# Query-softmax attention: exponentials by bank, folds and scalings of two tiles, key/value products in halves

## The chip, the core and the metric

One core of a Trainium2 chip runs the whole program: TensorE (matrix products into PSUM), VectorE, ScalarE, GpSimd, a sync engine that issues DMAs, and 16 DMA engines. The metric is the device time of one execution in microseconds, the median of several runs.

## What is computed

The program is a stack of four cross-attentions and four feed-forward layers over `x` (32 samples of 56 queries, 128 features) and a context of 32 x 1500 x 128. The change is in the second cross-attention only. Cut to what matters:

```python
def _L1_xattn_ref(queries, keys, values, Wq, bq, Wk, bk, Wv, bv, Wo, bo):   # keys = values = ctx_1024
    q = (queries @ Wq + bq).reshape(N, L, H, D)      # N=32, L=56, H=16, D=8
    k = (keys @ Wk + bk).reshape(N, S, H, D)         # S=1500
    v = (values @ Wv + bv).reshape(N, S, H, D)
    sm = jnp.einsum('nlhd,nshd->nlhs', q, k) / math.sqrt(D)
    sm = jax.nn.softmax(sm, axis=1)                  # over the queries l, not over the keys
    attn = jnp.einsum('nlhs,nshd->nlhd', sm, v).reshape(N, L, H * D)
    return attn @ Wo + bo
```

The softmax runs over the 56 queries, so each key has its own maximum and sum, and a tile of keys is finished alone.

## The kernel before

`query_softmax_attention` (lines 645 to 892) works through 32 samples in 16 pairs (`over_pairs`: the first and the last pair are written out, the rest is a loop). A sample is 12 tiles of 125 keys (NT = 12, KT = 125). Keys lie on partitions; a tile has 16 heads x 56 queries = 896 columns, in two PSUM banks of 448. Tiles alternate between banks 0, 1 and 2, 3. For tile s of the pair (step t within the sample) the engines do this, each in its own program order, tied by semaphores:

- TensorE: four score products (L715), each 224 columns, waiting for the exponential of tile s-2 that read these banks; then the subtraction of the maxima of tile s-1, two products of 448 columns (L724, `subtract`); then what the tables `ITEM_AT` and `REST_AT` place there for the next sample; then four output products of tile s-5 (L737, `output`, LAG = 5), which put 32-row results side by side in bank 4.
- VectorE: the maximum over the queries of each head (L881), then for tile s-3 the last sum (L855), its reciprocal into PSUM bank 5 (L857) and the values times the reciprocal (L862, `vz`).
- ScalarE: one exponential of both banks of tile s-1 (L797) into a ring of six tiles `p`.
- GpSimd: two folds of each tile of exponentials, 56 queries to 28 (L837) and 28 to 14 (L840).

`Front` prepares the next sample in six items through banks 6 and 7. Items 0 to 2 are keys: a product of 500 columns (L602), a copy to fp16 (L618, `key_hi`), a product that subtracts this copy from the bank (L624, `rest`) and a copy of what is left (L630, `key_lo`). Items 3 to 5 are values: a bias product (L605), four products of 128 columns (L609) and a copy (L636). An fp32 product is recorded as two matmuls, so L602 is x2 and L609 x8. Items stand at t = 1, 3, 5 (keys) and 7, 9, 11 (values), the rests at t = 2, 4, 6. When the three keys are there, the sync engine issues 16 DMAs that stack their four groups of rows (L588), and then loads the context of the sample after the next (L699). ScalarE also makes the masked queries of the next sample (L783, four a sample). Once a sample, `leave` moves bank 4 to SBUF with four masked copies (L806), and VectorE sums and copies them into `attnT` (L870, L873).

## Time and profile before

| | us |
|---|---|
| median of 3 runs | 4422.99 (4422.18 to 4429.4) |
| the profiled execution, its time | 4424.0 |
| its span in the trace | 4422.2 |
| first scores of this stage, start | 649.05 |
| last exponential of this stage, start | 1529.92 |

Over the whole span TensorE's matmuls are busy for 85%, VectorE for 65%, ScalarE for 51% and GpSimd for 38%. In the stretch from 655 to 1515 us, which is this stage nearly whole, the shares are 87%, 86%, 66% and 75%, and the granted TensorE clock is 1.00. A share is an average: an engine's own busy time, its idle time and who ended that idle time are read from the table by lines and from the waits; what one step costs is read from the distances between starts in the timeline. In those rows `a_ntop` is the negated maxima, `a_p` the exponentials, `a_f` the folds, `a_z` the sums, `a_vz` the scaled values, `a_ks` the stacked keys, and bracketed text at the end is the engine's idle time before the instruction and what ended it.

### The profile page before, as it was taken

To read this page: it belongs to the slowest core of one execution; us is meant where nothing else is said; L and a number is where in the kernel's file an instruction comes from. 1 tells how busy PE (TensorE), PEld (TensorE's weight loads), DVE (VectorE), ACT (ScalarE), POOL (GpSimd) and SP (SyncE) were. 2 spreads that over 40 slices of the span, in tenths; PEclk is the share of its full clock that TensorE was granted. 3 is DMA by queue.
4 is the path that set the end of the run, shared out by engine and by line. 5 is a ranking of instruction groups with operands and counts; after the bars stand their busy time and mean duration, and the time that the engine had idled before them with its cause. 6 is when DMAs were issued, how large, how long until landed. Compare 5 with 4: busy or idle time off the path is not lost. (4 is left out here: it accounts for less than half of the span.)

```text
span 4422.2 us, 102249 instructions
## 1 busy us (share of the span) xinstructions
PE 3758.9 (85%) x35774; PEld 2592.0 (59%) x35774; DVE 2873.8 (65%) x5701; ACT 2265.2 (51%) x4453; POOL 1674.0 (38%) x1439
## 2 busy tenths in 40 slices
PE   6776668888888828779999999999878999999857
PEld 3554444444444417548888888888634555555546
DVE  2113438888888862368888888888637667777553
ACT  1112336666666524246666666666414666666532
POOL 0001627777777663123333333333003333333153
PEclk8887889999999959889999999999988999999879
DMA  4553133333333210252111111111213222222212
GB/s 116 140 139 106 50 74 85 83 83 83 83 83 83 64 51 27 50 183 68 67 62 67 67 67 65 64 64 59 81 73 97 71 69 77 73 76 76 84 32 52
DMA packets 223812, 342.40 MB, mean 77 GB/s; under 512 B 25987, under 2 KB 156800, under 8 KB 222882
## 3 DMA queue, kind: packets, MB, share of 16 engines
q1 hardware_dynamic: 216934, 326.46, 25.5%
q0 software_dynamic: 6720, 13.78, 1.2%
q8 instruction: 106, 1.74, 0.2%
q14 instruction: 52, 0.43, 0.0%
HBM read 210.09 MB, written 40.83 MB: 57 GB/s over the span
## 5 line engine op out<-in xcount | busy, mean ns | idle before, releaser
L1221 ACT ACTIVATE a_pThi<-psum 125x512 f16<-125x512 f32 x672 | 380.6, 601 | 430.6 <-PE psum L1102 430.6
L1785 DVE TENSOR_REDUCE a_tops<-psum 112x2 f32<-112x1000 f32 x384 | 444.2, 1196 | 173.1 <-PE psum L1552 173.1
L837 POOL TENSOR_TENSOR a_f<-a_p 125x448 f32<-125x448 f32 x384 | 435.9, 1135 | 251.4 <-ACT a_p L797 236.2
L797 ACT ACTIVATE a_p<-psum 125x896 f32<-125x896 f32 x384 | 353.1, 920 | 291.6 <-PE psum L724 289.1
L1323 DVE TENSOR_REDUCE a_tops<-psum 128x1 f32<-128x500 f32 x672 | 436.0, 679 | 100.5 <-PE psum L1089 100.4
L881 DVE TENSOR_REDUCE a_ntop<-psum 125x16 bf16<-125x896 f32 x384 | 418.4, 1090 | 103.0 <-PE psum L715 100.3
L1120 PE MATMUL psum<-a_vhi,a_pThi 125*128 125x128 f16 x2688 | 474.1, 219 | 0.4 <-DVE a_a L1304 0.4
L1120 PE MATMUL psum<-a_vhi,a_pTlo 125*128 125x128 f16 x2688 | 472.6, 219 | 0.0
L1120 PE MATMUL psum<-a_vlo,a_pThi 125*128 125x128 f16 x2688 | 472.2, 219 | 0.0
L1681 ACT ACTIVATE a_p<-psum 125x448 f32<-125x448 f32 x768 | 376.1, 541 | 163.8 <-PE psum L1589 159.2
L1089 PE MATMUL psum<-a_cThi,a_qx 128*128 128x500 f16 x1344 | 432.2, 376 | 18.6 <-issue 14.9
L1272 DVE TENSOR_TENSOR a_pTlo<-psum,a_pThi 125x512 f16<-125x512 f32 x672 | 422.8, 685 | 0.5
L1237 ACT ACTIVATE a_p<-psum,a_shift 128x1000 f32<-128x1000 f32 x448 | 393.5, 893 | 19.4 <-DVE a_shift L1333 19.4
L1102 PE MATMUL psum<-ident,a_p 128*125 128x128 f32 x2688 | 378.4, 277 | 0.0
L1102 PEld LDWEIGHTS psum<-ident,a_p 128*125 128x125 f32 x2688 | 346.0, 188 | 30.4
L715 PE MATMUL psum<-a_qx,a_ks 128*125 128x224 f16 x1536 | 229.6, 272 | 125.1 <-ACT a_p L797 86.7
L1037 POOL TENSOR_TENSOR a_cThi<-a_ctxT,ones 128x1500 f16<-128x1500 f32 x32 | 86.0, 2687 | 628.4 <-PE psum L1089 559.3
L715 PEld LDWEIGHTS psum<-a_qx,a_ks 128*125 128x125 f16 x1536 | 147.7, 136 | 280.8 <-ACT a_p L797 204.1
L1717 POOL TENSOR_TENSOR a_khi<-a_k,ones 128x500 f16<-128x500 f32 x96 | 97.9, 1020 | 518.5 <-ACT a_k L1659 518.5
L1120 PEld LDWEIGHTS psum<-a_vlo,a_pThi 125*128 125x128 f16 x2688 | 263.3, 98 | 5.0
L1120 PEld LDWEIGHTS psum<-a_vhi,a_pThi 125*128 125x128 f16 x2688 | 262.3, 98 | 0.6 <-issue 0.6
L1120 PEld LDWEIGHTS psum<-a_vhi,a_pTlo 125*128 125x128 f16 x2688 | 262.0, 97 | 0.0
(377 smaller groups left out, 8470.2 us busy)
## 6 DMA issues: line engine op xcount, KB each, us to landing
a_ctxT<-in_ctxT SPq DMA_DIRECT2D x96, 750.0 KB, 4.3
a_ks<-a_khi SPq DMA_DIRECT2D x512, 93.8 KB, 2.1
a_ks<-a_klo SPq DMA_DIRECT2D x384, 93.8 KB, 2.2
sa_ctxT<-in_ctxT SPq DMA_DIRECT2D x32, 750.0 KB, 15.1
sa_cx<-in_ctx SPq DMA_DIRECT2D x32, 750.0 KB
a_cx<-in_ctx SPq DMA_DIRECT2D x32, 750.0 KB
qx_scratch<-a_stage SPq DMA_DIRECT2D x4, 3584.0 KB, 11.6
a_qx<-qx_scratch SPq DMA_DIRECT2D x32, 448.0 KB, 3.3
```

Source lines behind the costliest of these rows:

```text
L715: return nc.tensor.matmul(out[:, g % 2 * GQ:(g % 2 + 1) * GQ], front.ks[j][:, g, t * KT:(t + 1) * KT], qx[j][:, g, :], **flags)
L837: nc.gpsimd.tensor_tensor(f28[s % 2][:], pt[:, :, 0:28], pt[:, :, 28:56], ALU.add).then_inc(half_done, 1)
L881: nc.vector.tensor_reduce(ntop[s % 2][:].rearrange("p (a h) -> p a h", a=2), psum[0:KT, 2 * (s % 2):2 * (s % 2) + 2, 0:HALF].rearrange("p ...
L1089: last = nc.tensor.matmul(psum[:, m, 0:500], qx[j][:, q, r * 128:(r + 1) * 128], cT[j][c][:, keys], start=n == 0, stop=n == 2)
L1102: last = nc.tensor.transpose(psum[0:KT, T_BANK + i, m * D:(m + 1) * D], p[s % 2][:, t * KT:(t + 1) * KT], ident[:])
L1120: last = nc.tensor.matmul(psum[:, O_BANK, 0:c.stop - c.start], pT[s % 2][x][:, t, :], vs[j][y][:, t, c], start=t == 0 and n == 0, stop=t = ...
L1221: nc.scalar.activation(pT[s % 2][0][:, 4 * i:4 * i + 4, :].rearrange("p t n -> p (t n)"), psum[0:KT, T_BANK + i, :], ACT.Copy).then_inc(hi ...
L1237: nc.scalar.activation(p[s % 2][:].rearrange("p (a n) -> p a n", a=3)[:, at:to, :], psum[:, at:to, 0:500], ACT.Exp, bias=shift[:, s:s + 1] ...
L1272: nc.vector.tensor_tensor(pT[s % 2][1][:, t, :], psum[0:KT, T_BANK + i, :].rearrange("p (t n) -> p t n", t=4), pT[s % 2][0][:, t, :], ALU. ...
L1323: nc.vector.tensor_reduce(tops[:, s, m:m + 1], psum[:, m, 0:500], AX.X, ALU.max).then_inc(tops_done, 1)
L1681: nc.scalar.activation(p[s % NP][:, 2 * a:2 * a + 2, :].rearrange("p g n -> p (g n)"), bank(n)[0:KT, 0:HALVES], ACT.Exp, scale=scale).then ...
L1785: nc.vector.tensor_reduce(tops[0:QTOP, 2 * half:2 * half + 2, i, m], psum[0:QTOP, pair_at(n):pair_at(n) + 2, 0:500], AX.X, ALU.max).then_i ...
```

## The change

The other stages are left as they are. In this stage:

- Exponentials: two of 448 columns per tile, one per bank, each after its own half of the subtraction (`sub_ready` and `exp_done` now count banks). The first two scores of tile s wait for the first bank of tile s-2, the other two for the second.
- Folds, sums, reciprocals and scalings work on pairs of tiles: twice the elements, half the instructions. VectorE takes the sum and reciprocal in odd steps and the scaling in even ones. The ring `p` has 8 tiles, and `output` runs 7 tiles behind.
- Products of the items in halves: 250 columns of keys, or two of the four value products, in every step, after `output` and not before it. In steps 0 to 5 they are the values of the next sample, in 6 to 11 the keys of the sample after it. The rests stand at t = 8, 10 and at 0 of the next sample. The prologue makes three more key items, and context loads and stacking move accordingly.
- `leave` is one copy on ScalarE; GpSimd multiplies by the mask `own`, and VectorE sums after that.
- The next sample's masked queries stand at t = 2, 4 and 6 (two there).

TensorE in the loop body, where the sample's value items stand. Before (`a_ntop,a_ident` is the subtraction, `a_qx,a_ks` the scores, `a_p,a_vz` the output, `a_bv_pair` and `a_wv` a value item, REGISTER_ALU the arithmetic for a wait's value inside the loop):

```order
L724 MATMUL psum<-a_ntop,a_ident 125x448 x2
L49 REGISTER_ALU
L605 MATMUL psum<-a_bv_pair,a_share 125x512
L609 MATMUL psum<-a_wv,a_ctxT 125x128 x4
L737 MATMUL psum<-a_p,a_vz 32x224 x4
L715 MATMUL psum<-a_qx,a_ks 125x224 x4
L49 REGISTER_ALU
L724 MATMUL psum<-a_ntop,a_ident 125x448 x2
L737 MATMUL psum<-a_p,a_vz 32x224 x4
L715 MATMUL psum<-a_qx,a_ks 125x224 x4
```

TensorE there after the change, from a step's first half of an item to the next step's second half:

```order
L608 MATMUL psum<-a_bv_pair,a_share 125x512
L612 MATMUL psum<-a_wv,a_ctxT 125x128 x2
L49 REGISTER_ALU
L726 MATMUL psum<-a_qx,a_ks 125x224 x2
L49 REGISTER_ALU
L726 MATMUL psum<-a_qx,a_ks 125x224 x2
L49 REGISTER_ALU
L734 MATMUL psum<-a_ntop,a_ident 125x448 x2
L49 REGISTER_ALU
L744 MATMUL psum<-a_p,a_vz 32x224 x4
L612 MATMUL psum<-a_wv,a_ctxT 125x128 x2
```

The item moved behind the output and is cut in two, and the scores have a wait between their halves.

VectorE in a steady stretch of the first sample, before:

```order
L881 TENSOR_REDUCE a_ntop<-psum 125x16
L855 TENSOR_REDUCE a_z<-a_f 125x16
L857 RECIPROCAL psum<-a_z 125x16
L862 TENSOR_TENSOR a_vz<-a_v,psum 125x128
L881 TENSOR_REDUCE a_ntop<-psum 125x16
```

and VectorE after the change:

```order
L916 TENSOR_REDUCE a_ntop<-psum 125x16
L877 TENSOR_REDUCE a_z<-a_f 125x32
L880 RECIPROCAL psum<-a_z 125x32
L916 TENSOR_REDUCE a_ntop<-psum 125x16
L888 TENSOR_TENSOR a_vz<-a_v,psum 125x256
L916 TENSOR_REDUCE a_ntop<-psum 125x16
```

Two steps now hold one sum, one reciprocal and one scaling, and a maximum stands between the reciprocal and the scaling.

The core of the diff. Of long removed pieces only the added lines stand; the removed ones are in the functions printed above:

```diff
+    def product(self, pe, k, j, i, half):
...
+        if half == 0:
+            if i == 0:
+                pe.wait_ge(self.ctxT_in[j], (k + 1) * 16)
+            reach(pe, self.free, k, 2 * self.ITEMS, self.ITEMS * j + i - 1)
         if i < 3:
+            last = nc.tensor.matmul(bank[:, half * 250:(half + 1) * 250], self.wk[:],
+                                    self.ctxT[j][:, i * 500 + half * 250:i * 500 + (half + 1) * 250],
+                                    start=half == 0, stop=half == 1, skip_group_check=True)
         else:
+            if half == 0:
+                nc.tensor.matmul(bank[0:KT, :], self.share[:, 0:KT], self.bias[:].unsqueeze(1).broadcast_to([D, 4, D]),
+                                 start=True, stop=False, skip_group_check=True)
+            for n in range(2 * half, 2 * half + 2):
...
+        if half == 1:
...
             last.then_inc(self.ready, 1)
...
+        RING = 8
+        p = sb("p", [KT, RING, H, LQ])
...
-        ITEM_AT = {1: 0, 3: 1, 5: 2, 7: 3, 9: 4, 11: 5}
-        REST_AT = {2: 0, 4: 1, 6: 2}
-        LAG = 5
...
+        TILES, PAIRS = 2 * NT, NT
+        LAG = 7
+        O_BANK = 4
...
+            sp.wait_ge(front.ready, front.ITEMS)
+            sp.dma_start(front.ctxT[0][:], ctxT_d[2]).then_inc(front.ctxT_in[0], 16)
             def step(k):
                 for j, first, last in samples(k):
                     if not last:
+                        reach(sp, exp_done, k, 2 * TILES, 2 * NT * j)
                         front.stack(sp, *after(k, j))
+                    if not (isinstance(k, int) and 2 * k + j + 3 >= B):
+                        reach(sp, front.ready, k, 12, 6 * (j + 1) + 6)
+                        sp.dma_start(front.ctxT[1 - j][:], ctxT_d[2 * k + j + 3]).then_inc(front.ctxT_in[1 - j], 16)
+            over_inner_pairs(sp, step)
...
+            def scores(k, j, s):
+                t = s % NT
+                for a in range(2):
+                    reach(pe, exp_done, k, 2 * TILES, 2 * (s - 2) + a + 1)
+                    for g in range(2):
+                        last = nc.tensor.matmul(psum[0:KT, 2 * (s % 2) + a, g * GQ:(g + 1) * GQ],
...
+                last.then_inc(s_ready, 1)
...
             def subtract(k, s):
+                reach(pe, top_done, k, TILES, s + 1)
                 for a in range(2):
+                    nc.tensor.matmul(psum[0:KT, 2 * (s % 2) + a, 0:HALF], identh[:],
+                                     ntop[s % 2][:, 8 * a:8 * a + 8].unsqueeze(2).broadcast_to([KT, 8, LQ]),
+                                     start=False, stop=True, skip_group_check=True).then_inc(sub_ready, 1)
...
+                reach(pe, vz_done, k, PAIRS, s // 2 + 1)
...
+                        scores(k, j, s)
                         if not (first and t < 1):
-                            subtract(k, s)
-                        if t in REST_AT and not last_sample:
-                            front.rest(pe, *after(k, j), REST_AT[t])
-                        if t in ITEM_AT and not last_sample:
-                            front.product(pe, *after(k, j), ITEM_AT[t])
+                            subtract(k, s - 1)
                         if not (first and t < LAG):
-                            output(k, s)
+                            output(k, s - LAG)
+                        if t == 0 and not first and not last_sample:
+                            front.rest(pe, *after(k, j), 2)
+                        if t in (8, 10) and not final:
+                            front.rest(pe, *following(k, j), (t - 8) // 2)
+                        if t < 6 and not last_sample:
+                            front.product(pe, *after(k, j), 3 + t // 2, t % 2)
+                        elif t >= 6 and not final:
+                            front.product(pe, *following(k, j), (t - 6) // 2, t % 2)
...
             def exponentials(k, s):
+                for a in range(2):
+                    reach(act, sub_ready, k, 2 * TILES, 2 * s + a + 1)
+                    reach(act, o_ready, k, TILES, s - RING + 1)
+                    nc.scalar.activation(p[:, s % RING, 8 * a:8 * a + 8, :].rearrange("p h q -> p (h q)"),
+                                         psum[0:KT, 2 * (s % 2) + a, 0:HALF], ACT.Exp, scale=scale).then_inc(exp_done, 1)
             def leave(k, j):
+                reach(act, o_ready, k, TILES, NT * j)
+                reach(act, own_done, k, 2, j - 1)
+                nc.scalar.activation(ox[:].rearrange("p h q -> p (h q)"), psum[:, O_BANK, 0:GQ],
+                                     ACT.Copy).then_inc(o_done, 1)
+            QUERIES_AT = {2: (0,), 4: (1,), 6: (2, 3)}
...
+                        s = NT * j + t
+                        if t == LAG and not first:
+                            leave(k, j)
                         if not (first and t < 1):
-                        if t in REST_AT and not last_sample:
-                        if t in ITEM_AT and not last_sample:
+                            exponentials(k, s - 1)
+                        if t in QUERIES_AT and not last_sample:
+                            for g in QUERIES_AT[t]:
+                                queries(*after(k, j), g)
+                        if t == 0 and not first and not last_sample:
+                            front.key_lo(act, *after(k, j), 2)
+                        if t in (8, 10) and not final:
+                            front.key_lo(act, *following(k, j), (t - 8) // 2)
+                        if t in (1, 3, 5) and not last_sample:
+                            reach(act, vz_done, k, PAIRS, (NT * (j - 1) + 2 * (t + 1)) // 2)
+                            front.value(act, *after(k, j), 3 + t // 2)
+                        if t in (7, 9, 11) and not final:
+                            front.key_hi(act, *following(k, j), (t - 7) // 2)
...
+            def mask(k, j):
+                reach(pool, o_done, k, 2, j)
+                reach(pool, picked, k, 2, j - 1)
+                nc.gpsimd.tensor_tensor(own_ox[:], ox[:], own[:].unsqueeze(2).broadcast_to([D, GH, LQ]),
+                                        ALU.mult).then_inc(own_done, 1)
             def step(k):
+                for j, first, _ in samples(k):
+                    for m in range(NT // 2):
+                        u = NT // 2 * j + m
+                        if m == 3 and not first:
+                            mask(k, j)
+                        reach(pool, exp_done, k, 2 * TILES, 4 * (u + 1))
+                        at = 2 * u % RING
+                        pt = p[:, at:at + 2].rearrange("p a h q -> p (a h) q")
+                        nc.gpsimd.tensor_tensor(f28[u % 2][:], pt[:, :, 0:28], pt[:, :, 28:56], ALU.add).then_inc(half_done, 1)
+                        reach(pool, half_done, k, PAIRS, u + 1)
+                        reach(pool, z_done, k, PAIRS, u - 1)
+                        nc.gpsimd.tensor_tensor(f14[u % 2][:], f28[u % 2][:, :, 0:14], f28[u % 2][:, :, 14:28],
+                                                ALU.add).then_inc(tree_done, 1)
             over_pairs(pool, step)
+            mask(NPAIR, 0)
...
+            def invert(k, u):
+                reach(dve, tree_done, k, PAIRS, u + 1)
+                nc.vector.tensor_reduce(z[u % 2][:], f14[u % 2][:], AX.X, ALU.add).then_inc(z_done, 1)
+                reach(dve, z_done, k, PAIRS, u + 1)
+                reach(dve, vz_done, k, PAIRS, u - 1)
+                nc.vector.reciprocal(rz[u % 2], z[u % 2][:]).then_inc(rz_done, 1)
+            def values(k, u):
+                j, t = 2 * u // NT % 2, 2 * u % NT
+                reach(dve, rz_done, k, PAIRS, u + 1)
+                reach(dve, o_ready, k, TILES, 2 * (u - 1))
                 if t == 0:
+                    reach(dve, front.free, k, 2 * front.ITEMS, front.ITEMS * (2 * u // NT + 1))
...
+                    vz[u % 2][:].rearrange("p a h d -> p (a h) d"),
+                    front.v[j][:, t:t + 2, :].rearrange("p a (h d) -> p (a h) d", h=H),
+                    rz[u % 2].unsqueeze(2).broadcast_to([KT, 2 * H, DH]), ALU.mult).then_inc(vz_done, 1)
...
+                reach(dve, own_done, k, 2, j)
...
+            def pair_work(k, s, first):
+                if s % 2 == 1:
+                    if not (first and s < 5):
+                        invert(k, s // 2 - 2)
+                elif not (first and s < 6):
+                    values(k, s // 2 - 3)
```

## Rows read from the trace of the kernel before

**Rows 1.** By line, 700 to 1500 us: xcount, then busy, mean ns, then idle

```profile
L837 POOL TENSOR_TENSOR a_f<-a_p 125x448 f32<-125x448 f32 x348 | 395.0, 1135 | 167.9 <-ACT a_p L797 152.8 <-DVE a_z L855 15.1
L881 DVE TENSOR_REDUCE a_ntop<-psum 125x16 bf16<-125x896 f32 x349 | 380.3, 1090 | 71.2 <-PE psum L715 68.5
...
L855 DVE TENSOR_REDUCE a_z<-a_f 125x16 f32<-125x224 f32 x348 | 130.6, 375 | 0.0
L862 DVE TENSOR_TENSOR a_vz<-a_v,psum 125x128 f32<-125x128 f32 x348 | 99.9, 287 | 19.7 <-PE psum L737 3.2
L857 DVE RECIPROCAL psum<-a_z 125x16 f32<-125x16 f32 x348 | 90.8, 261 | 12.0
```

**Rows 2.** Waits, 700 to 1500 us: total us, times, longest us

```profile
ACT a_p L797 <- PE psum L724: 250.3, 304, 2.7
...
PE psum L715 <- DMA a_ks<-a_klo: 23.5, 29, 1.8
```

**Rows 3.** Timeline of the sync engine, three of its issues: start us, us

```profile
703.71 0.58 SPq L699 DMA_DIRECT2D a_ctxT<-in_ctxT  x1
...
1029.99 5.02 SPq L588 DMA_DIRECT2D a_ks<-a_klo  x8
...
1475.77 0.35 SPq L699 DMA_DIRECT2D a_ctxT<-in_ctxT  x1
```

**Rows 4.** Timeline, last sample of the stage: start us, us, idle before

```profile
1520.20 0.92 ACT L797 ACTIVATE a_p<-psum 125x896 f32<-125x896 f32 x1 [1.06 <-PE psum L724]
...
1521.17 0.60 PE L715 MATMUL psum<-a_qx,a_ks 128*125 128x224 f16 x4 [0.49 <-ACT a_p L797]
...
1522.18 0.92 ACT L797 ACTIVATE a_p<-psum 125x896 f32<-125x896 f32 x1 [1.07 <-PE psum L724]
```

**Rows 5.** Timeline of TensorE: value tile, bare tile, key item, residual

```profile
1024.88 0.54 PE L724 MATMUL psum<-a_ntop,a_ident 125*125 125x448 bf16 x2
1025.26 0.38 PE L605 MATMUL psum<-a_bv_pair,a_share 128*125 128x512 f16 x1
1025.48 1.03 PE L609 MATMUL psum<-a_wv,a_ctxT 128*125 128x128 f32 x8
1026.44 0.59 PE L737 MATMUL psum<-a_p,a_vz 125*32 125x224 f32 x8
1026.96 0.60 PE L715 MATMUL psum<-a_qx,a_ks 128*125 128x224 f16 x4
1027.39 0.54 PE L724 MATMUL psum<-a_ntop,a_ident 125*125 125x448 bf16 x2
1027.87 0.58 PE L737 MATMUL psum<-a_p,a_vz 125*32 125x224 f32 x8
...
1044.04 1.00 PE L602 MATMUL psum<-a_ctxT,a_wk 128*128 128x500 f32 x2
1044.97 0.59 PE L737 MATMUL psum<-a_p,a_vz 125*32 125x224 f32 x8
...
1046.30 0.37 PE L624 MATMUL psum<-a_khi,a_minus 128*128 128x500 f16 x1
1046.61 0.58 PE L737 MATMUL psum<-a_p,a_vz 125*32 125x224 f32 x8
```

**Rows 6.** Timeline: first key product, and a later one's weight load

```profile
627.43 1.08 PE L602 MATMUL psum<-a_ctxT,a_wk 128*128 128x500 f32 x2 [2.08 <-DMA a_ctxT<-in_ctxT]
...
1043.85 0.38 PEld L602 LDWEIGHTS psum<-a_ctxT,a_wk 128*128 128x128 f32 x2
```

**Rows 7.** Timeline of ScalarE, another stage: two exponentials of 448 columns

```profile
3701.15 0.98 ACT L1681 ACTIVATE a_p<-psum 125x448 f32<-125x448 f32 x2
```

**Rows 8.** Timeline: COPY into attnT beside GpSimd's fold, then ahead of it

```profile
1468.15 0.60 POOL L840 TENSOR_TENSOR a_f<-a_f 125x224 f32<-125x224 f32 x1
1468.18 0.62 DVE L873 COPY attnT<-a_attn 128x56 f32 x1
...
1495.22 0.19 DVE L873 COPY attnT<-a_attn 128x56 f32<-128x56 f32 x1
```

More of the change, by code:

```diff
@@ L706, in _ @@
             pe.wait_ge(front.weights_in, 64)
-            for i in range(6):
-                front.product(pe, 0, 0, i)
-                if i < 3:
-                    front.rest(pe, 0, 0, i)
-            pe.wait_ge(ident_done, 1)
-            def score(out, j, t, g, **flags):
-                return nc.tensor.matmul(out[:, g % 2 * GQ:(g % 2 + 1) * GQ], front.ks[j][:, g, t * KT:(t + 1) * KT],
-                                        qx[j][:, g, :], **flags)
+            for sample, items in (((0, 0), range(6)), ((0, 1), range(3))):
+                for i in items:
+                    for half in range(2):
+                        front.product(pe, *sample, i, half)
+                    if i < 3:
+                        front.rest(pe, *sample, i)
@@ L718, in subtract @@
             def subtract(k, s):
-                s -= 1
-                j, t = s // NT % 2, s % NT
-                reach(pe, top_done, k, 2 * NT, s + 1)
+                reach(pe, top_done, k, TILES, s + 1)
                 for a in range(2):
-                    last = nc.tensor.matmul(psum[0:KT, 2 * (s % 2) + a, 0:HALF], identh[:],
-                                            ntop[s % 2][:, 8 * a:8 * a + 8].unsqueeze(2).broadcast_to([KT, 8, LQ]),
-                                            start=False, stop=True, skip_group_check=True)
@@ L744, in step @@
             def step(k):
+                final = isinstance(k, int) and k == NPAIR - 1
                 for j, first, last_sample in samples(k):
@@ L773, in _ @@
             act.wait_ge(front.weights_in, 64)
-            for i in range(3):
-                front.key_hi(act, 0, 0, i)
-                front.key_lo(act, 0, 0, i)
-            for i in range(3, 6):
-                front.value(act, 0, 0, i)
+            for sample, items in (((0, 0), range(6)), ((0, 1), range(3))):
+                for i in items:
+                    if i < 3:
+                        front.key_hi(act, *sample, i)
+                        front.key_lo(act, *sample, i)
+                    else:
+                        front.value(act, *sample, i)
             q.wait_stacked(act)
@@ L792, in exponentials @@
             def exponentials(k, s):
-                s -= 1
-                reach(act, sub_ready, k, 2 * NT, s + 1)
-                reach(act, o_ready, k, 2 * NT, s - 5)
-                nc.scalar.activation(p[s % 6][:].rearrange("p (a h) q -> p a (h q)", a=2),
-                                     psum[0:KT, 2 * (s % 2):2 * (s % 2) + 2, 0:HALF], ACT.Exp,
-                                     scale=scale).then_inc(exp_done, 1)
-            def leave(k, j):
-                reach(act, o_ready, k, 2 * NT, NT * j)
-                reach(act, picked, k, 2, j - 1)
-                for h in range(GH):
-                    last = nc.scalar.activation(own_ox[:, h, :], psum[:, 4, h * LQ:(h + 1) * LQ], ACT.Identity,
-                                                scale=own[:, h:h + 1])
-                last.then_inc(o_done, 1)
+                for a in range(2):
[3 more added lines that the diff above has]
+                                         psum[0:KT, 2 * (s % 2) + a, 0:HALF], ACT.Exp, scale=scale).then_inc(exp_done, 1)
@@ L812, in step @@
                     for t in range(NT):
+                        s = NT * j + t
+                        if t == LAG and not first:
+                            leave(k, j)
                         if not (first and t < 1):
-                            exponentials(k, NT * j + t)
-                        if t == LAG - 1 and not first:
-                            leave(k, j)
-                        if 1 <= t <= GH and not last_sample:
-                            queries(*after(k, j), t - 1)
-                        if t in REST_AT and not last_sample:
-                            front.key_lo(act, *after(k, j), REST_AT[t])
@@ L827, in _ @@
             over_pairs(act, step)
-            exponentials(NPAIR, 0)
+            exponentials(NPAIR, -1)
             leave(NPAIR, 0)
@@ L884, in step @@
                             AX.X, ALU.max, negate=True).then_inc(top_done, 1)
-                        if not (first and t < 3):
-                            normalise(k, s)
+                        pair_work(k, s, first)
                         if t == LAG + 2 and not first:
@@ L889, in _ @@
             over_pairs(dve, step)
-            for s in range(3):
-                normalise(NPAIR, s)
+            for s in range(5):
+                pair_work(NPAIR, s, False)
             attention(NPAIR, 0)
```

93 lines of the change are left out of this document (23 added, 70 removed).

## Prediction, made before the changed kernel was run

> **What bounds the kernel now.** The change touches one stage, the first query-softmax attention, so I read that stage alone. Its 32 samples have 12 tiles each. Each sample issues one context load: from the one at 703.71 to the one at 1475.77 us it is 28 samples (27 loads lie between), 772.06 / 28 = 27.57 us each, or 2.30 us per tile [rows 3]. The table by lines between 700 and 1500 us gives the busy time of one tile on each engine [rows 1]: VectorE 1.090 + 0.375 + 0.261 + 0.287 = 2.01 us, GpSimd 1.135 + 0.600 = 1.74 us (its small fold is in [rows 8]). Both are under 2.30, so neither sets the pace by itself. The waits say who does [rows 2]: ScalarE's exponential waits 250 us for TensorE's subtraction.
>
> The last sample, which prepares no next one, shows the bare loop. TensorE starts the scores at 1521.17, ScalarE starts the exponential at 1522.18 (1.01 us later), and exponentials start every 1.98 us [rows 4]. The loop is: the exponential of tile s-2 ends, scores s, subtraction s-1, exponential s-1. So 12 x 1.98 = 23.8 us of the 27.57 are this loop, and 3.8 us come on top in tiles that also carry a key or value product. There TensorE has no idle time ahead of it; I read its costs from start to start [rows 5]:
> - scores to subtraction 1026.96 to 1027.39 = 0.43, subtraction to output 0.48, output to next scores (1026.44 to 1026.96) 0.52: a bare step occupies 1.43 us;
> - a value item adds 0.38 + 0.22 + 0.96 - 0.48 = 1.08 (bias 0.22, four products 0.86);
> - a key item adds 0.38 + 0.93 - 0.48 = 0.83;
> - a residual ("rest") adds 0.38 + 0.31 - 0.48 = 0.21.
> Thus a value tile takes 2.51, a key tile 2.26, and the bare or rest tiles wait at 1.98: 3 x 2.51 + 3 x 2.26 + 6 x 1.98 = 26.2. The missing 1.4 us are the wait for stacked keys (23.5 us in 29 samples, 0.8 each [rows 2]), the four copies of `leave`, and the attention row on VectorE. The bound is thus an alternation: heavy tiles are TensorE's, light tiles are the loop's, and neither lends its slack to the other.
>
> **The change part by part.**
>
> Exponentials by bank. One exponential of 896 columns takes 0.92 us; two of 448 back to back take 0.98 [rows 4, 7], so ScalarE pays 0.06 x 12 = 0.7 us a sample, beside idle time. What it buys is on the loop. The first half starts one subtraction of 448 columns (0.19 us, half of the 0.38) sooner, at 1.01 - 0.19 = 0.82 after the scores. Both end at 1.80, and the second pair of scores, half of 0.43 into the next step, may start. The loop then needs 1.80 + 0.04 - 0.22 = 1.62 us per step in place of 1.98.
>
> Products in halves. Each of the 12 steps carries half an item; the three rests stay whole. TensorE's own time is then 12 x 1.43 + 3 x 1.08 + 3 x 0.83 + 3 x 0.21 = 17.16 + 3.24 + 2.49 + 0.63 = 23.52 us a sample if cutting costs nothing. The lightest step is 1.43 + 0.42 = 1.85, above the 1.62 of the loop, so TensorE becomes the bound in every step, and the sum is the period. What cutting costs is not in the trace. Nearest from below: 0, since the key item's weights start loading at 1043.85, 0.19 us ahead of its matmul at 1044.04, under the subtraction [rows 5, 6]. But the item now stands behind the output. From above: the whole load of a product's first weights is exposed, 0.19 us in each of 12 steps, 2.3 us. I take the row nearest to a first product with nothing ahead of it: 1.08 us cold against 1.00 us [rows 5, 6], 0.08 x 9 steps that begin with an fp32 product = 0.7. Sum 24.2.
>
> The Trainium skill, "TensorE: Matmul & The Clock Gate", section "The mechanism", says that a weight load overlaps a running matmul only when the row group differs. By that rule all 12 loads would be exposed, at the upper bound, and the sample would be 25.8. This trace disagrees where full-array products follow each other (the 0.19 just shown), so I stay near the lower bound.
>
> Keys two samples ahead. The 16 stacking DMAs of a sample are issued by the sync engine behind the third key copy. That now falls in step 0 instead of step 6, so the 10 us that it takes to issue them (8 take 5.02 us [rows 3]) are over long before the next sample, and the 0.8 us wait goes. Nothing is late next: the context load behind them on that queue is wanted only a sample later. At the start three more key items run while the first stack is still being issued, so I cost them at nothing; uncovered they would be 3 products of 1.08 [rows 6] and, as an estimate, as long again for their copies, 6 us once.
>
> Folds and scalings of two tiles. GpSimd: 1.135 - 0.600 = 0.535 us for 224 elements [rows 1, 8], so 896 elements are 2.21 us and 448 are 1.14. With 0.24 us of gaps, a pair takes 3.58 us and a sample 21.5, plus 0.6 for the new mask (as 224 elements): 22.1, under 24.2. VectorE: from 0.375 (224) and 1.090 (896) [rows 1], 1.06 ns per element. A pair costs 2 x 1.09 + 0.61 + 0.28 + 0.42 = 3.49; a sample 20.9 instead of 24.1, plus about 1.0 of attention row either way (a COPY of 0.62 [rows 8] and a reduction of 224 elements, 0.375 by [rows 1]). This shortens no path that TensorE waits on; it only stops VectorE and GpSimd from becoming the bound. The deeper lag (7) and ring (8) give the pair its time: the scaling of pair u stands in step 2u+6, the output that wants it in 2u+7.
>
> `leave`. Four copies become one on ScalarE, and GpSimd multiplies. The attention row now waits for ScalarE and then GpSimd. In step 9 VectorE has the maximum, an inversion and the attention row, 1.09 + 0.61 + 0.28 + 1.0 = 3.0 us, in step 10 a maximum and a scaling, 1.5: together 4.5 against 4.0 for two of TensorE's steps. I charge 0.3 us a sample, between 0 and this 0.5. Queued behind that row on VectorE is the maximum of tile 10, for which TensorE's subtraction waits.
>
> Edges. The last exponential is now followed by a fold of a pair, not of one tile (+1.6 us), and a mask (+0.6), in part for the shorter `leave`: about +2 us. The last sample goes from 1.98 to GpSimd's 1.8 per tile: -2 us. They cancel.
>
> **Sum.** A sample goes from 27.57 to 24.2 + 0.3 = 24.5 us, and 31 samples carry items: 31 x 3.07 = 95 us. The profiled execution has a span of 4422.2 and a time of 4424.0; the median of three is 4423.0. I set the sum against that: 4328 us.
>
> **Rivals.**
> 1. The cut exponentials buy nothing and the loop stays at 1.98. The steps would be 2.29 (step 0), 2 x 2.08, 3 x 1.98, 4 x 1.98 and 2 x 2.14 = 24.6, with the attention row 24.9: 27.57 - 24.9 = 2.7, x 31 = 83, time 4340. So most of the gain rests on levelling TensorE, not on the exponentials. Against: the two halves in 0.98. Chance 0.14.
> 2. VectorE's COPY into attnT is held up by a fold. Now it starts at 1468.18 with GpSimd's second fold (1468.15, 0.60 us) and takes 0.62 instead of 0.19; both end within 0.05 us [rows 8]. The first fold now lasts 2.21. If the COPY falls just behind its start, step 10's maximum is late by up to 2 us. My placement has it behind the second fold, in GpSimd's gap; that margin is some 0.5 us. Price 1.5 us x 31 = 46, time 4374. Chance 0.14.
> The Trainium skill, "SBUF — State Buffer", section "Who interferes with whom", has the rule for this: a Vector copy in a two-port mode and a GpSimd instruction exclude each other for a whole instruction. The trace agrees (0.62 against 0.19).
> 3. The exposed weight loads come nearer to their upper bound, and the second wait inside the scores costs too: 25.5 us, x 31 = 64 saved, time 4359. Chance 0.10.
> 4. Cutting costs nothing and VectorE is never late: 23.6 us, 123 saved, time 4300. Chance 0.08.
> 5. Slower: GpSimd becomes the bound. It decides TensorE's pace from a pair of (24.5 - 0.6) / 6 = 4.0 us, and the kernel is slower than before from (27.57 - 0.6) / 6 = 4.5 us. That asks for 1.27 times my 3.58. At 1.4 times the element price (4.9 us) a sample is 30.0, +75 us, time 4498. For it: no fold of 896 elements is in the trace, and the first now waits for two tiles. Against: the two fold sizes lie 0.535 us apart with hardly any fixed part. Chance 0.04.
> 6. Gain and loss cancel (a mixture of 2, 3 and a late VectorE): about 4420. Chance 0.03.
>
> The forecast keeps 0.47. The range reaches from case 4 to just beyond the end of case 2 (2 us of delay instead of 1.5, some 4388): 4299 to 4388. A measurement of this kernel tells 0.2% (9 us) from no change; faster than that 0.93, within it 0.03, slower 0.04.
>
> **What would show it.** The interval of context loads should be 24.5 us. TensorE's steps should be about 1.9, 2.1 with a value item's first half or a rest, 2.3 in step 0. ScalarE's wait for the subtraction should shrink, with its exponentials in pairs under 1.0 us. The wait for stacked keys should be gone. GpSimd's large fold should be 2.2 us. Rival 2 would show as a COPY of up to 2.4 us followed by a late maximum; rival 3 as output-to-product starts well above 0.52; rival 1 as idle ahead of the scores in most steps; rival 5 as VectorE waiting for the folds. I am wrong if TensorE waits in most steps though its own work is 23.5 us.

## The result and the profile after

The changed kernel takes 4389.65 us (median of 4, 4383.06 to 4396.92), the kernel before 4422.59 (median of 4, 4420.05 to 4429.4): ratio 0.9918, 95% interval 0.9898 to 0.9938. It is faster, by 33 us and not by 95; the median lies 1.65 us above the end of the range. The profiled execution took 4396.92 us. Its page begins:

```profile
span 4395.1 us, 103499 instructions
...
PE 3781.6 (86%) x35966; PEld 2637.9 (60%) x35966; DVE 2768.8 (63%) x5125; ACT 2286.5 (52%) x4741; POOL 1619.2 (37%) x1087
```

**The changed stage did what was forecast.** The sync engine's timeline after, where [rows 3] stood before (start us, us):

```profile
994.43 5.02 SPq L588 DMA_DIRECT2D a_ks<-a_klo  x8
999.74 0.34 SPq L705 DMA_DIRECT2D a_ctxT<-in_ctxT  x1
...
1018.73 5.02 SPq L588 DMA_DIRECT2D a_ks<-a_klo  x8
1024.03 0.35 SPq L705 DMA_DIRECT2D a_ctxT<-in_ctxT  x1
...
1048.29 0.35 SPq L705 DMA_DIRECT2D a_ctxT<-in_ctxT  x1
```

Two samples last 48.55 us; over 25 samples (708.9 to 1315.2 us) one lasts 24.25, where 24.5 was forecast and 27.57 stood before. The table by lines after, 700 to 1450 us (50 us shorter than the window of before), answers [rows 1] (xcount, then busy us, mean ns, then idle):

```profile
L916 DVE TENSOR_REDUCE a_ntop<-psum 125x16 bf16<-125x896 f32 x358 | 389.2, 1087 | 95.1 <-PE psum L726 86.7 <-PE psum L734 6.0
L861 POOL TENSOR_TENSOR a_f<-a_p 125x896 f32<-125x896 f32 x180 | 375.6, 2087 | 134.8 <-ACT a_p L805 134.4
...
L726 PE MATMUL psum<-a_qx,a_ks 128*125 128x224 f16 x1432 | 199.9, 260 | 0.4
...
L864 POOL TENSOR_TENSOR a_f<-a_f 125x448 f32<-125x448 f32 x181 | 183.4, 1014 | 15.4 <-POOL a_f L861 2.3
L877 DVE TENSOR_REDUCE a_z<-a_f 125x32 f32<-125x448 f32 x182 | 110.9, 609 | 2.0 <-POOL a_f L864 2.0
...
L888 DVE TENSOR_TENSOR a_vz<-a_v,psum 125x256 f32<-125x256 f32 x182 | 74.8, 411 | 0.1
L880 DVE RECIPROCAL psum<-a_z 125x32 f32<-125x32 f32 x182 | 65.7, 361 | 7.6
```

And its waits, which answer [rows 2] (total us, times, longest us):

```profile
ACT a_p L805 <- PE psum L734: 103.6, 159, 1.8
DVE a_ntop L916 <- PE psum L726: 86.7, 144, 0.8
```

ScalarE's wait for the subtraction fell from 250 us in 800 to 104 in 750, the wait for stacked keys is gone, and TensorE is idle for only 0.4 us ahead of 1432 score products. VectorE and GpSimd waited for the others before too; neither sets the pace now. TensorE's timeline, which answers [rows 5] (the further pieces are of the same sample and are used below):

```profile
1016.24 0.59 PE L744 MATMUL psum<-a_p,a_vz 125*32 125x224 f32 x8
1016.76 0.43 PE L608 MATMUL psum<-a_bv_pair,a_share 128*125 128x512 f16 x1
1017.02 0.60 PE L612 MATMUL psum<-a_wv,a_ctxT 128*125 128x128 f32 x4
1017.46 0.55 PE L726 MATMUL psum<-a_qx,a_ks 128*125 128x224 f16 x4
1017.84 0.54 PE L734 MATMUL psum<-a_ntop,a_ident 125*125 125x448 bf16 x2
1018.32 0.58 PE L744 MATMUL psum<-a_p,a_vz 125*32 125x224 f32 x8
1018.83 0.70 PE L612 MATMUL psum<-a_wv,a_ctxT 128*125 128x128 f32 x4
1019.37 0.55 PE L726 MATMUL psum<-a_qx,a_ks 128*125 128x224 f16 x4
...
1024.73 0.69 PE L603 MATMUL psum<-a_ctxT,a_wk 128*128 128x250 f32 x2
1025.26 0.55 PE L726 MATMUL psum<-a_qx,a_ks 128*125 128x224 f16 x4
1025.64 0.54 PE L734 MATMUL psum<-a_ntop,a_ident 125*125 125x448 bf16 x2
1026.32 0.59 PE L744 MATMUL psum<-a_p,a_vz 125*32 125x224 f32 x8
...
1028.96 0.58 PE L603 MATMUL psum<-a_ctxT,a_wk 128*128 128x250 f32 x2
1029.38 0.55 PE L726 MATMUL psum<-a_qx,a_ks 128*125 128x224 f16 x4
...
1033.30 0.55 PE L726 MATMUL psum<-a_qx,a_ks 128*125 128x224 f16 x4
1033.92 0.59 PE L734 MATMUL psum<-a_ntop,a_ident 125*125 125x448 bf16 x2
```

No gap stands ahead of the scores: from scores to scores a step lasts 1.91 us here, and 2.08 with a bias product (1019.37 to 1021.45). Behind this stage comes a feed-forward layer, and then the third cross-attention. That one sees its first scores at 1856.7 us instead of 1962.7: 106 us are in hand there, of which 31 x 3.32 = 103 are these samples.

**They are given back in a stage that the change does not touch,** the third cross-attention (softmax over the keys). Its score line in the kernel before (duration ns min/median/max, first and last start us):

```profile
L1089 PE MATMUL psum<-a_cThi,a_qx x1344: 372/374/626, 1962.7 to 3168.2; 128*128 128x500 f16 x192
```

and after:

```profile
L1123 PE MATMUL psum<-a_cThi,a_qx x1344: 372/374/626, 1856.7 to 3147.1; 128*128 128x500 f16 x192
```

The same code took 1205.5 us and takes 1290.4: +84.9. What follows it is 6 us shorter: -106.0 + 84.9 - 6.0 = -27.1, the difference of the spans. TensorE runs this stage as a loop over 14 pairs of samples, with 13 returns; from branch to branch a pass takes 75.5 us before and about 82.0 after. At the end of each pass one gap appears (timeline of TensorE after; the first row is the last product of a pass):

```profile
2337.74 0.28 PE L1165 MATMUL psum<-ident,a_a 128*128 128x128 f32 x1
...
2341.94 0.59 PE L1123 MATMUL psum<-a_cThi,a_qx 128*128 128x500 f16 x1 [3.92 <-issue]
2342.33 0.62 PE L1123 MATMUL psum<-a_cTlo,a_qx 128*128 128x500 f16 x1
...
2349.78 0.37 PE L1123 MATMUL psum<-a_cThi,a_qx 128*128 128x500 f16 x1
2349.99 0.37 PE L1123 MATMUL psum<-a_cTlo,a_qx 128*128 128x500 f16 x1
```

"issue" means that this view shows nothing that the engine waited for. The record of the branch back (TensorE's sequencer, in this stage: ns min/median/max, first and last start us) says where the time goes. Before:

```profile
L56 PEldq COMPARE_BRANCH  x14: 76/208/218, 2114.1 to 3095.3; - x14
```

and after:

```profile
L56 PEldq COMPARE_BRANCH  x14: 79/4861/5800, 2008.0 to 3074.2; - x14
```

The branch takes 4.86 us instead of 0.21. The products after the gap take 0.6 us instead of 0.37; windows over the same place show why (window, us, PE busy, granted clock, DMA share, GB/s):

```profile
2270.00:2340.00 70.00, 68.02 (x744) 1.00 0.18 62
2340.00:2346.00 6.00, 4.06 (x11) 0.51 0.37 110
2346.00:2352.00 6.00, 6.00 (x61) 0.92 0.04 11
2352.00:2420.00 68.00, 68.00 (x744) 1.00 0.16 56
```

The granted clock falls from 2.4 to 1.2 GHz inside the gap, while TensorE idles (the window from 2340 us on shows 0.51), and is back at 2.4 within the window after it (0.92). 3.9 us of gap, 2.0 lost at half clock (4.06 busy) and 0.5 in the next window are 6.4 us, and 84.9 / 13 returns of the loop are 6.5. Part 3 of the page names a suspect. In the kernel before:

```profile
q8 instruction: 106, 1.74, 0.2%
```

and after:

```profile
q8 instruction: 223, 3.65, 0.3%
```

(packets, MB.) A packet of this queue has 16384 bytes, and one comes for each 256 or so recorded TensorE instructions; from this pace I read that it brings TensorE's own instructions. Before, none arrives between the first return of the loop and the last; after, 9 do in each of the 13 passes, and 13 x 9 = 117 is the whole difference of the two counts.

### The profile page after: what moved, and what is told of

It reads as the page before. It is cut to its first block and busy times, and to the rows that moved or that the text cites. A ratio compares the mean times of both kernels' runs of the same rounds, so it can differ in the third digit from the quotient of the medians.

```text
span 4395.1 us, 103499 instructions
## 1 busy us (share of the span) xinstructions
PE 3781.6 (86%) x35966; PEld 2637.9 (60%) x35966; DVE 2768.8 (63%) x5125; ACT 2286.5 (52%) x4741; POOL 1619.2 (37%) x1087
## 5 line engine op out<-in xcount | busy, mean ns | idle before, releaser
L1123 PE MATMUL psum<-a_cThi,a_qx 128*128 128x500 f16 x1344 | 448.2, 389 | 71.3 <-issue 67.5
L861 POOL TENSOR_TENSOR a_f<-a_p 125x896 f32<-125x896 f32 x192 | 400.7, 2087 | 212.8 <-ACT a_p L805 212.4
L1715 ACT ACTIVATE a_p<-psum 125x448 f32<-125x448 f32 x768 | 375.7, 541 | 162.8 <-PE psum L1623 158.1
L805 ACT ACTIVATE a_p<-psum 125x448 f32<-125x448 f32 x768 | 375.5, 541 | 119.6 <-PE psum L734 115.0
L1136 PEld LDWEIGHTS psum<-ident,a_p 128*125 128x125 f32 x2688 | 356.4, 193 | 33.2 <-issue 3.4
L1123 PEld LDWEIGHTS psum<-a_cThi,a_qx 128*128 128x128 f16 x1344 | 135.4, 101 | 213.0 <-issue 88.3
L1123 PE MATMUL psum<-a_cTlo,a_qx 128*128 128x500 f16 x672 | 260.9, 388 | 0.0
```

The source lines that it names most:

```text
L805: nc.scalar.activation(p[:, s % RING, 8 * a:8 * a + 8, :].rearrange("p h q -> p (h q)"), psum[0:KT, 2 * (s % 2) + a, 0:HALF], ACT.Exp, sca ...
L861: nc.gpsimd.tensor_tensor(f28[u % 2][:], pt[:, :, 0:28], pt[:, :, 28:56], ALU.add).then_inc(half_done, 1)
L1123: last = nc.tensor.matmul(psum[:, m, 0:500], qx[j][:, q, r * 128:(r + 1) * 128], cT[j][c][:, keys], start=n == 0, stop=n == 2)
L1136: last = nc.tensor.transpose(psum[0:KT, T_BANK + i, m * D:(m + 1) * D], p[s % 2][:, t * KT:(t + 1) * KT], ident[:])
L1715: nc.scalar.activation(p[s % NP][:, 2 * a:2 * a + 2, :].rearrange("p g n -> p (g n)"), bank(n)[0:KT, 0:HALVES], ACT.Exp, scale=scale).then ...
```

## Experiments

"Place" below is the number of TensorE instructions recorded from the last packet of that queue to the end of the loop's first pass, modulo 256; readings scatter by some 20 (the kernel before with 22 products should stand at 212 + 88 - 256 = 44 and reads 70). In the expectations, Theory A is that the place of the loop's code decides, Rival B that something else which the change leaves behind does. The time of a sample is read in the changed stage, between the sync engine's context loads. It repeats: the changed kernel's own trace and five more of its stage (experiments 1 to 4) all give 24.26 us over 28 samples, and the kernel before with and without the pads 27.60 to 27.78 over 29.

**1. Extra instructions ahead.** In the first block of the program, with n = 44:

```diff
+            @block.tensor
+            def _(pe):
+                pe.wait_ge(const_done, 1)
+                for _ in range(44):
+                    nc.tensor.matmul(psum[:, 0, 0:8], ones[:], ones[:, 0:8], start=True, stop=True)
```

> The changed kernel with 44 extra products of 8 columns on TensorE in its very first block, long before the changed stage; their results are overwritten, nothing is left out. They add 176 instructions (44 products in two passes, each a weight load and a multiplication) ahead of everything. Theory A (code placement): the later stage, whose TensorE loop body is about 1688 instructions long, is slow after the change (82.0 us an iteration against 75.5 before) only because the body now begins at another place in the program and is fetched again in each iteration. Shifted by 176 it fits again: 75.5 us an iteration, 16 iterations less about 6 us each, with the pad's own time (under 5 us) 4300 to 4315 us. The packets of the instruction queue go back from 223 to near 110. Rival B (the later stage is slow because of something that the change left behind in time or in memory: another phase of the DMAs, buffers, semaphores): the pad changes nothing, 82 us an iteration and 4390 to 4400 us.

> The kernel before with the same 44 products in the first block, nothing else changed and nothing left out. Theory A (code placement): the body of the later loop is moved by 176 instructions, no longer stays resident, and the stage runs at about 82 us an iteration instead of 75.5: 4500 to 4515 us in all, with the instruction queue at over 200 packets. Rival B (the change itself disturbs the later stage): 75.5 us an iteration and 4423 to 4430 us.

Both expectations from the placement theory failed. Changed kernel: 4425.69 us (ratio 0.9994, 0.998 to 1.0007), still 9 packets and 82 to 84 us a pass. Kernel before: 4432.91 (1.0019, 1.0009 to 1.0029), still no packets and 75.5 us. The pad puts off TensorE's first other work by 10.4 us. The changed kernel's third cross-attention also takes 1305.0 us in place of 1290.4, a slower return that stays unexplained: its branch back takes 6.5 us instead of 4.9. The passes came out as rival B said, but that does not show rival B: the place, read from the traces, is one that I had only counted before, and counted wrongly. It is 212 before and 148 with the pad, 88 after and 18 with the pad. A body of 1686 recorded instructions is 6.59 packets, so by this count it reaches into 7 or 8 of them, and which it is changes only in part of the places. A pad of 176 jumped from one slow place to another and from one fast place to another.

**2. The same pad behind the loops** (after the output is written):

> The changed kernel with the same 44 products, but in the last block, behind all loops; nothing is left out. It tells the place of the pad from its being there. Theory A: the later loop begins where it did, stays at 82 us an iteration, and the time is 4390 to 4400 us. If extra instructions anywhere helped (Rival C: the size of the program or its alignment as a whole), it would be near 4305 us.

4405.62 us (one run), 223 packets and one more, 82 us a pass, place 90. Extra code as such does not bring the stage back.

**3. 22 products instead of 44,** aimed at the places read:

> The changed kernel with 22 extra products in the first block (88 instructions of TensorE) instead of 44; nothing is left out. The first pads did not flip the later stage, but their traces place it: the instruction queue's 16384-byte packets come every 256 instructions of TensorE, and from the last of them to the end of the later loop's body there are 212 instructions in the kernel before and 140 with its pad of 176 (both run 75.5 us an iteration, and no packets come in the loop), but 88 in the changed kernel and 8 or 264 with its pad of 176 (both 82 to 83 us, 9 packets in each iteration). Theory A', the place of the body within 256 instructions decides, its length of 1686 being 6.59 times 256: fast for an interval of about 106 places, which holds 140 to 212, slow for the other 150. 88 more instructions bring 88 to 176, the middle of the fast places: 75.5 us an iteration, no packets in the loop, and in all 4390 less 14 iterations of 6.5 us plus 5 us for the pad, 4300 to 4312 us. Rival B (the state that the change leaves behind slows the later stage, wherever its code stands): 82 us an iteration, 4390 to 4400 us.

> The kernel before with the same 22 products, nothing left out. Theory A': 212 + 88 = 300, which is 44 in the next 256, among the slow places: 82 us an iteration, packets of the instruction queue in every iteration (over 220 in all), and 4423 + 91 + 5 = 4515 to 4525 us. Rival B (only the change slows the later stage): 75.5 us an iteration and 4423 to 4432 us.

Both flipped. Changed kernel with pad: 4315.14 us (5 runs, 4303.98 to 4323.59), ratio 0.9745 (0.9726 to 0.9763). Its page, and its third cross-attention:

```profile
span 4311.7 us, 103587 instructions
...
q8 instruction: 107, 1.75, 0.2%
```

```profile
L1123 PE MATMUL psum<-a_cThi,a_qx x1344: 372/374/627, 1853.7 to 3060.4; 128*128 128x500 f16 x192
```

Kernel before with pad: 4516.32 us, ratio 1.0199 (1.0182 to 1.0217), with the attention code of both stages untouched:

```profile
q8 instruction: 223, 3.65, 0.3%
```

```profile
L1089 PE MATMUL psum<-a_cThi,a_qx x1344: 372/374/627, 1970.5 to 3258.2; 128*128 128x500 f16 x192
```

1206.7 us with the changed kernel, 1287.7 with the old one: the stage's time goes with the place and not with the change. The branch back goes with it: its median is 0.21 us in the changed kernel with the pad and 4.88 in the kernel before with it. The pad of 22 costs next to nothing, as TensorE idles for the first 9.9 us anyway.

**4. No-operations as a pad** (`pe.nop(nofuse=True)`, 88 and 256 of them):

> The changed kernel with 88 no-operation instructions of TensorE in the first block in place of the 22 products; nothing is left out. If an instruction counts by its place in the program and not by what it does, this is fast as well: 75.5 us an iteration and 4295 to 4308 us, a little below the run with the products, as no product is executed. If no-operations take no room in the program, it is as the changed kernel, 4390 us. Rival B: 4390 us too.

> The changed kernel with 256 no-operations in the first block, one whole packet of instructions; nothing is left out. Theory A' (only the place within 256 counts): as the changed kernel, 88 instructions from the last packet to the end of the body, 82 us an iteration, 4390 to 4405 us. If more instructions ahead help as such, or the right theory has another period, the later stage would run at 75.5 us an iteration and the time be near 4310 us.

4404.68 us (ratio 0.9941) and 4398.13 (one run), places 86 and 94. Neither tests the theory: both traces hold 103499 instructions and 223 packets, as the changed kernel's; the no-operations never reached the program (176 instructions in experiment 2 brought one more packet, 256 here none). They are repeats of it, so the period of 256 was not tried by a pad of 256.

**5. One exponential for both banks,** the rest as changed:

```diff
-                for a in range(2):
-                    reach(act, sub_ready, k, 2 * TILES, 2 * s + a + 1)
-                    reach(act, o_ready, k, TILES, s - RING + 1)
-                    nc.scalar.activation(p[:, s % RING, 8 * a:8 * a + 8, :]...
+                reach(act, sub_ready, k, 2 * TILES, 2 * s + 2)
+                reach(act, o_ready, k, TILES, s - RING + 1)
+                nc.scalar.activation(p[:, s % RING]..., psum[0:KT, 2 * (s % 2):2 * (s % 2) + 2, 0:HALF]...
```

> The changed kernel with one exponential for both banks of a key tile, as before the change; everything else as changed, nothing left out. Read in the changed stage alone, as the interval between the loads of the samples' context rows: 24.27 us a sample in the changed kernel. Theory A (my prediction's step: exponentials by bank take the path from the last subtraction to the first weighted sum from about 1.0 us to 0.5 us a key tile): 24.27 goes to 26 us or more. Rival D (the exponentials by bank buy nothing because TensorE's own work of 23.5 us a sample and VectorE bind): within 0.3 us of 24.27. TensorE's code is not touched by it, so the later stage should stay at 82 us an iteration by the code placement theory; the total is then 4390 to 4400 us by Rival D and about 4450 by the other.

```profile
L705 SPq FUSED_REGOPS  x26: 51/58/71, 713.9 to 1350.5; - x26
```

(The arithmetic ahead of each context load: first and last start.) (1350.5 - 713.9) / 25 = 25.46 us a sample, 1.21 more; 4440.35 us in all (one run, as in experiments 6 and 7). Between the two expectations and nearer to the first: halving them is worth 1.2 us a sample, not nothing.

**6. Whole items at odd steps:**

```diff
-                            front.product(pe, *after(k, j), 3 + t // 2, t % 2)
+                            for half in range(2 * (t % 2)):
+                                front.product(pe, *after(k, j), 3 + t // 2, half)
```

> The changed kernel with the key and value products whole at the odd key tiles instead of a half at each tile; everything else as changed, nothing left out. Read in the changed stage alone, between the loads of the samples' context rows: 24.27 us a sample in the changed kernel, 27.57 before, 25.45 with one exponential for both banks. Theory P (my prediction: TensorE's sum of work bounds the sample, the evening out takes a wait away only while some pass's path is longer than its cover): a whole product is 1.08 us in one pass and the exponential of 0.98 us for two banks has come by bank, so 0.3 to 1.0 us a sample more, 24.6 to 25.3. Rival (the halves are the main part of the gain): 26 us or more. TensorE's instruction count is the same by the source, so the later stage stays at 82 us an iteration and the total lies at 4400 to 4425 us by the first, over 4445 by the rival.

```profile
L705 SPq FUSED_REGOPS  x26: 51/58/71, 711.6 to 1346.9; - x26
```

25.41 us a sample, 1.16 more, just over the range given; 4423.82 us in all. Evening out is worth as much as the exponentials.

**7. GpSimd and VectorE tile by tile again** (both folds, sum, reciprocal, scaling; each of the five as below):

```diff
-                nc.vector.tensor_reduce(z[u % 2][:], f14[u % 2][:], AX.X, ALU.add).then_inc(z_done, 1)
+                for a in range(2):
+                    half = slice(H * a, H * (a + 1))
+                    nc.vector.tensor_reduce(z[u % 2][:, half], f14[u % 2][:, half, :], AX.X, ALU.add).then_inc(z_done, 1)
```

> The changed kernel with GpSimd's two folds and VectorE's sum, inversion and scaling of the values made tile by tile again, at the same places of the order, all else as changed, nothing left out. 24.27 us a sample in the changed kernel. By the rows of the kernel before, the two tiles at once save VectorE some 0.3 to 0.5 us a pair. Theory P (TensorE's sum bounds the sample after the change; VectorE idles about 0.2 us a tile waiting for TensorE): most of it is absorbed, 24.3 to 25.0 us a sample, total 4390 to 4410 us. Rival (VectorE's work is what binds, and its saving is the main gain): 6 pairs of 0.4 us or more, 26.5 us or more a sample, total over 4450 us. The later stage stays at 82 us an iteration, as TensorE's instructions are the same.

```profile
L705 SPq FUSED_REGOPS  x26: 51/58/71, 710.4 to 1327.7; - x26
```

24.69 us, 0.44 more, 4409.69 us in all: as expected, most of VectorE's saving is absorbed. By the rows it is some 2.8 us a sample (six pairs of 4.03 us before, 3.56 after).

**8. Exponentials by bank in the kernel before, and nothing else:**

> The kernel before with the exponentials by bank alone (and the subtractions signalled by bank), all else as before, nothing left out. 27.57 us a sample before. Theory P: two exponentials of half the size are ready in time for the weighted sums, but in the kernel before VectorE works about 2 us a key tile and its normalisation of single tiles follows the same chain, so at most half of the 1.2 us a sample that the step was worth in the changed kernel: 27.0 to 27.6 us, the total 4405 to 4425 us, with the later stage at 75.5 us. Rival (ScalarE's two fixed costs make it late for the front's copies): above 27.6 us a sample, over 4425 us. If the exponential was the only thing on the path: 26.4 us and 4385 us.

27.08 us a sample (729.4 to 1460.6 us, 27 samples), 0.49 less: within the range, and more than the 0.2 by which the kernel before varies. But the total is 4492.93 us (one run) and not 4405 to 4425: 223 packets, and the third cross-attention lasts 1287.3 us. The extra waits are instructions too, and the body now stands at place 14. A pad of 30 products should bring it back:

> The kernel before with exponentials by bank, as in the run of that name, and 30 extra products of 8 columns in the first block (120 instructions of TensorE), nothing left out. That run's later stage was slow (82 us an iteration), and its trace puts the end of the later loop's body 28 instructions behind the last packet. Theory A': 28 + 120 = 148, among the fast places (140 to 212 are known): 75.5 us an iteration, no packets in the loop, 27.0 us a sample in the earlier stage as in that run, and in all 4422 less 31 samples of 0.55 us plus 3.5 us for the products beyond TensorE's first idle 9.9 us: 4400 to 4415 us, a ratio of 0.995 to 0.998 to the kernel before. Rival (the added waits themselves slow the later stage, not the place): 82 us an iteration and 4490 to 4500 us.

4409.74 us, ratio 0.996 (0.9946 to 0.9974), 106 packets, stage 1205.4 us. The same small edit reads as +1.7% (one run against one) or as -0.4% by where it leaves a loop two stages on.

All kernels by place:

```
kernel                          place  packets  third cross-attention
before                           212     106    75.5 us a pass
changed + 22 products            184     107    75.5
before + 44 products             148     107    75.5
before, two exps + 30 products   132     106    75.5
changed, and exps. 2, 4, 5, 6   85-94  223-224  82
changed, tile by tile             70     223    82
before + 22 products              70     223    82
changed + 44 products             18     224    83
before, two exps                  14     223    82
```

## Why the prediction missed

**The step that failed** is the first sentence, "The change touches one stage, so I read that stage alone", and with it the Sum, which carries every other stage over at its old time. In its place stands +84.9 us in the third cross-attention, which alone turns 4328 into 4413 and outweighs every rival. No rival had it: all six stayed inside the changed stage. What the runs showed: the branch that returns the third cross-attention's loop takes 4.9 us instead of 0.2 where the loop's code stands in a slow place, and experiments 3 and 8 move it in and out of such places. Without it, by the 22 products, the time is 4315, inside the range and 13 us under the forecast.

- Exponentials by bank: right. Rival 1 falls (1.21 us a sample in experiment 5). But the prediction took most of the gain for the levelling, at 24.9 us a sample without the halved exponentials, and that was wrong: it is 25.46, and undoing either loses 1.2 of the 3.32.
- Products in halves: the bound moved to TensorE as said. From the rows above, a bare step is 0.38 + 0.48 + 0.51 = 1.37 (1.43 said). A value item adds 0.70 + 0.54 = 1.24 (1.08 said), and a key half 0.53 (1024.73 to 1025.26), so 1.06 an item (0.83 said). A half right behind a residual costs less (0.42, 1028.96 to 1029.38), and over a whole sample cutting comes to 0.9 us, where 0.7 was charged between 0 and 2.3. Rival 3 did not come.
- `leave`: 0.3 said. TensorE's output waits for the copy, 1025.64 to 1026.32 instead of 0.48, and one subtraction waits for the maximum behind the attention row, 1033.30 to 1033.92 instead of 0.38: 0.20 + 0.24 = 0.4, and 0.5 a sample over the 25.
- Keys ahead: the wait for them is gone, as said. Neither this part nor `leave` was undone alone, so what each is worth in the 3.32 is not shown.
- Folds and scalings: 2.09 and 1.01 us (2.21 and 1.14 said), sum 0.61, reciprocal 0.36 (0.28), scaling 0.41. GpSimd idles 134 us of 750 for the exponentials, so rival 5 was far off.
- Rival 2 did not come. The COPY takes 0.19 us in the median (0.62 before); it falls in the gap between the second fold's end (911.05) and the next first fold (911.79), as placed:

```profile
910.04 1.01 POOL L864 TENSOR_TENSOR a_f<-a_f 125x448 f32<-125x448 f32 x1
911.79 2.09 POOL L861 TENSOR_TENSOR a_f<-a_p 125x896 f32<-125x896 f32 x1 [0.74 <-ACT a_p L805]
```

```profile
911.21 0.19 DVE L900 COPY attnT<-a_attn 128x56 f32 x1
```

- Sample: 24.25 against 24.5. In part that is luck: 12 bare steps are 0.7 us shorter than said, which more than pays for the 0.2 too little charged for cutting and the 0.2 for `leave`. Edges: 3 us better than "cancel".

What is shown is that the place decides whether packets of instructions come in every pass, and that the return then stalls. Why is my inference: the loop's instructions stay in a store of TensorE while they reach into 7 packets, and are fetched anew each pass when they reach into 8. In a slow pass 9 packets come, which would be 8 and one fetched ahead; a fast pass would need 7 and one. The Trainium skill, "Runtime: NRT & Kernel Launch", section "Instruction fetch mechanics", gives TensorE 128 KiB, filled in blocks of 16 KiB, which is 8 such packets, and warns that a taken branch to a block outside the ones it holds stalls. The trace agrees on the size of a block (16384-byte packets) and on the stall (3.92 us); that eight are held, no run here shows by itself. That page could have raised the question before the run. It also calls the store two blocks deep (32 KiB) with purely sequential prefetch, by which this loop would stall in every pass; the kernel before shows 13 returns without a packet. The edges of the fast places, between 94 and 132 and between 212 and 270 (which is 14 again), were not searched, nor was it tested that 256 instructions ahead change nothing.

## What to carry over

An edit to one stage moves the code of all later ones, and here that cost a loop of 6.59 packets 6.5 us a pass. Compare the instruction queue's packets and the time of TensorE's branches before and after. If the packets double, shift the loop by some cheap instructions ahead of it. Only one length of body was seen to do this; from which length on it can happen is not shown. Judge a part by the interval inside its stage, not by the total, when a total can jump by 85 us for another reason.

## What the runs showed of the hardware

- A TensorE loop of 1686 recorded instructions returns in 0.21 us at some places of its code and in 4.9 us at others, where 9 packets of instructions come in every pass.
- The gap at a loop's return costs more than itself: in or just behind the 3.9 us of idle TensorE the clock goes to 1.2 GHz for 3.4 to 6.8 us, and the pass is 6.5 us longer in all.
- 88 instructions at the program's start, with 1 us of work exposed, are worth -75 us in one kernel and +86 in the other.
- The fastest kernel of this study is the changed one with those 22 products, 2.55% under the kernel before.
